# Row sums through a spare PSUM bank, adjacency in sixteen paced transfers, and masks and maxima at other rows

## The edit

- Each 256 KB adjacency transfer becomes four of 64 KB, with rows of 512 B. In the body the second, third and fourth of them wait for gathered rows 8, 10 and 12 of the head.
- In tiles 0 to 3 the partial sums of a head lie in PSUM bank 1, in tiles 8 to 11 in bank 3; the last of the 16 sums goes to `acc`. VectorE waits for the fourth copy of `wcomb` before the tiles begin.
- The mask comes ahead of the second `choose_place`, behind row 6.
- In tiles 4 to 7 the row maximum moves from behind row 0 to behind row 2, and the choice, the graph pieces and `add_head` change places with it. `norm_stats` comes behind row 2 in all tiles.

```diff
--- before.py
+++ after.py
@@ -321,9 +321,12 @@
             sp.dma_start(wq_s[:], wq).then_inc(ld_late, 16)
             sp.dma_start(wo_s[:], wo.rearrange("(h d) n -> d h n", d=D)).then_inc(ld_late, 16)
 
-            def load_part(g, c):
-                cols = slice(c * BANK, (c + 1) * BANK)
-                sp.dma_start(adj_s[:, cols], adj_v[:, g, cols]).then_inc(adj_part[c], 16)
+            def load_part(g, c, t=None, h=None):
+                for i in range(QUADS):
+                    if i and t is not None:
+                        sp.wait_ge(row_in[2 * i + 6], nth(t, h) * 16)
+                    cols = slice(c * BANK + i * P, c * BANK + (i + 1) * P)
+                    sp.dma_start(adj_s[:, cols], adj_v[:, g, cols]).then_inc(adj_part[c], 16)
 
             sp.wait_ge(adj_free, 1)
             sp.dma_start(adj_s, adj_v[:, 1, :]).then_inc(adj_in, 16)
@@ -335,14 +338,14 @@
                 for c in range(QUADS):
                     if pieces == MH:
                         sp.wait_ge(mask_made, 2 * QUADS * t + c + 1)
-                        load_part(2 * t + 3, c)
+                        load_part(2 * t + 3, c, t, c)
                     if c == 1 and first:
                         sp.wait_ge(res_ready, t)
                         sp.dma_start(out_v[:, t - 1, :], x1[:, t - 1, :]).then_inc(out_done, 16)
                 if pieces == MH and first < 6:
                     for c in range(QUADS):
                         sp.wait_ge(mask_made, 2 * QUADS * t + QUADS + c + 1)
-                        load_part(2 * t + 4, c)
+                        load_part(2 * t + 4, c, t, GH + c)
 
             over_tiles(sp, T, body)
             sp.wait_ge(res_ready, NT)
@@ -1087,7 +1090,7 @@
             def mask_quarter(g, par, c):
 
                 cols = slice(c * BANK, (c + 1) * BANK)
-                dve.wait_ge(adj_part[c], g * 16 - 16)
+                dve.wait_ge(adj_part[c], (g - 1) * 16 * QUADS)
                 nc.vector.tensor_scalar(mask[par][:, cols], adj_s[:, cols], 0.0, MASKED, ALU.is_le,
                                         ALU.mult).then_inc(mask_made, 1)
 
@@ -1137,17 +1140,20 @@
 
             def combine(t, h, k):
 
-                to = acc[:, h % SUMS, :]
+                total = acc[:, h % SUMS, :]
+                bank = 1 if t < 4 else 3 if 8 <= t < 12 else None
+                part = total if bank is None else bank_s[bank][:, 0:2 * D]
                 dve.wait_ge(row_in[k], nth(t, h) * 16)
                 if k == 0:
-                    if not (isinstance(t, int) and t == 0 and h < SUMS):
+                    if t or h >= SUMS:
                         dve.wait_ge(kv_ready, nth(t, h) - (SUMS - BUFFERS))
                     if weighed[0]:
                         dve.wait_ge(dve_step, weighed[0])
-                    ins = nc.vector.tensor_scalar(to, rows[:, k, :], wgt[:, h, k:k + 1], None, ALU.mult)
+                    ins = nc.vector.tensor_scalar(part, rows[:, k, :], wgt[:, h, k:k + 1], None, ALU.mult)
                 else:
                     dve.wait_ge(*done[0])
-                    ins = nc.vector.scalar_tensor_tensor(to, rows[:, k, :], wgt[:, h, k:k + 1], to, ALU.mult, ALU.add)
+                    ins = nc.vector.scalar_tensor_tensor(total if k == TOPK - 1 else part, rows[:, k, :],
+                                                         wgt[:, h, k:k + 1], part, ALU.mult, ALU.add)
                 if k % 4 == 3:
                     ins.then_inc(row_free, 1)
                     done[0] = (row_free, nth(t, h, RING_PARTS, k // 4) + RING_PARTS)
@@ -1355,6 +1361,7 @@
             graph_start(1, 0)
             dve.wait_ge(sim_done, 1)
             choose_a(0, 1)
+            dve.wait_ge(wc_done, 4)
             settle(T)
             restart()
 
@@ -1373,37 +1380,56 @@
                     g = 2 * t + (2 if h < GH else 3)
                     chunks = chunks_of(first, h - 2) if first or h > 1 else 0
                     split_max = chunks > 2
+                    late_max = chunks == 2
                     combine(t, h, 0)
                     if split_max:
                         row_max_half(t, h - 2, chunks, 0)
+                    elif late_max:
+                        if choose:
+                            choose_first(t, h + 2)
                     elif chunks:
                         row_max(t, h - 2, chunks)
                     combine(t, h, 1)
                     if split_max:
                         row_max(t, h - 2, chunks)
+                    elif late_max:
+                        if choose:
+                            choose_place(h + 2, 0)
                     elif h < pieces:
                         graph_piece(t, h, (0,))
                     combine(t, h, 2)
-                    if h < pieces:
+                    if late_max:
+                        row_max(t, h - 2, chunks)
+                    elif h < pieces:
                         graph_piece(t, h, (1,))
+                    if h == (2 if first else 5) and nxt:
+                        norm_stats(x1[:, t + 1, :])
                     combine(t, h, 3)
-                    if first or h > 2:
+                    if late_max:
+                        if h < pieces:
+                            graph_piece(t, h, (0,))
+                    elif first or h > 2:
                         add_head(t, h - 3, chunks_of(first, h - 3))
                         if h == 2:
                             dve.sem_inc(res_ready, 1)
                     combine(t, h, 4)
-                    if choose:
+                    if late_max:
+                        if h < pieces:
+                            graph_piece(t, h, (1,))
+                    elif choose:
                         choose_first(t, h + 2)
-                    if h == (2 if first else 5) and nxt:
-                        norm_stats(x1[:, t + 1, :])
                     combine(t, h, 5)
-                    if choose:
+                    if late_max:
+                        add_head(t, h - 3, chunks_of(first, h - 3))
+                        if h == 2:
+                            dve.sem_inc(res_ready, 1)
+                    elif choose:
                         choose_place(h + 2, 0)
                     combine(t, h, 6)
+                    if masks:
+                        mask_quarter(g, int(h < GH), h % GH)
                     if choose:
                         choose_place(h + 2, 1)
-                    if masks:
-                        mask_quarter(g, int(h < GH), h % GH)
                     combine(t, h, 7)
                     if follow:
                         index_match(t, h + 1)
```

## The computation

```python
def gnn(x, adj, W, a, gamma, beta):            # x 2048 x 128, 4 heads of 32
    h = (x @ W).reshape(n, heads, head_dim)
    e = src[:, :, None] + dst.T[None, :, :]
    e = jnp.where(e > 0, e, ALPHA * e)
    e = jnp.where(adj[:, None, :] > 0, e, NEG_INF)
    out = jnp.einsum('nhm,mhd->nhd', softmax(e), h).reshape(n, 128)
    return (out - mu) / jnp.sqrt(var + LN_EPS) * gamma + beta

def ffn(x, Wq_pk, pk_keys, Wq, keys_table, values_table, Wo):     # 8 heads of 128
    q = (x @ Wq).reshape(b, n, HEADS, DIM) * DIM ** (-0.5)
    kv_scores, indices = _pk(x, Wq_pk, pk_keys)                   # 16 of 128*128 per head
    k = jnp.einsum('bnhk,bnhkd->bnhd', kv_scores, keys_table[ind])
    v = jnp.einsum('bnhk,bnhkd->bnhd', kv_scores, values_table[ind])
    attn = softmax(where(causal, jnp.einsum('bihd,bjhd->bhij', q, k), neg))
    return jnp.einsum('bhij,bjhd->bhid', attn, v) ... @ Wo

x = x + gnn(layernorm(x), adj, ...)
x = x + ffn(layernorm(x), ...)
```

## The kernel as it stood

| | |
|---|---|
| time, median of 3 runs | 2715.93 us (2713.76 to 2716.53) |
| the profiled execution | 2712.6 us, span 2710.8 us |
| GpSimd (POOL) busy | 2006.0 us, 74% |
| VectorE (DVE) busy | 2233.2 us, 82% |
| TensorE (PE) busy | 1849.9 us, 68%, mean granted clock 0.764 |
| ScalarE (ACT) busy | 1253.4 us, 46% |
| chain that ended last | POOL 40%, issue 26%, DMA 15%, DVE 10%, PE 6% |

### One profiled run, no edit

How to read it: one execution, slowest core, us unless ns; L and a number is a source line. 1 busy time by engine, 2 the same in 40 slices (tenths; PEclk the granted TensorE clock), 3 DMA queues, 4 the chain that set the end, 5 groups by cost and what they waited for, 6 DMA issues and landing times.

```text
span 2710.8 us, 36938 instructions
## 1 busy us (share of the span) xinstructions
PE 1849.9 (68%) x8974; PEld 1403.0 (52%) x9094; DVE 2233.2 (82%) x8408; ACT 1253.4 (46%) x2708; POOL 2006.0 (74%) x2056
## 2 busy tenths in 40 slices
PE   7677777877778878888645455455455666665666
PEld 5455555655556667666434344344344454454454
DVE  5888888888888888888878887887888888888884
ACT  5455555546556565665543232332333433333333
POOL 2777777777777777777777777777777777777774
PEclk8567777667777787787767777777777788788778
DMA  3433434444343444333333333333333333333332
GB/s 91 119 113 115 118 115 115 117 116 115 115 118 114 115 114 118 114 104 105 105 105 106 104 105 105 104 105 105 106 105 106 103 105 106 103 106 104 106 105 65
DMA packets 111790, 292.60 MB, mean 108 GB/s; under 512 B 34160, under 2 KB 37872, under 8 KB 111216
## 3 DMA queue, kind: packets, MB, share of 16 engines
q0 software_dynamic: 98304, 268.57, 34.6%
q1 hardware_dynamic: 13008, 21.59, 2.6%
q10 hardware_dynamic: 288, 0.28, 0.0%
HBM read 289.25 MB, written 1.05 MB: 107 GB/s over the span
## 4 chain that ended last, share of the span: by engine, by line
POOL 40%; issue 26%; DMA 15%; DVE 10%; PE 6%; ACT 2%; POOLq 1%; DVEq 0%; ACTq 0%; PEldq 0%
POOL rows L372 40%; DMA rows<-kv,idx 14%; DVE acc L1150 6%; PE p_c L829 1%; PE p_o L866 1%; PE p_x L788 1%; DVE best L1183 1%; PE p_s L855 1%; PE p_c L756 1%; DVE idx L1245 0%; ACT k_t L462 0%; DVE v L1102 0%; PE p_c L843 0%; ACT pt L456 0%; ACT prob L495 0%
## 5 line engine op out<-in xcount | busy, mean ns | idle before, releaser
L372 POOL DMA_INDIRECT rows<-kv,idx x2048 | 1985.7, 970 | 652.3 <-issue 612.1
L1150 DVE SCALAR_TENSOR_TENSOR acc<-rows,wgt,acc 128x256 f32<-128x256 f32 x1920 | 924.0, 481 | 369.7 <-DMA rows<-kv,idx 348.2
L788 PE MATMUL p_x<-cst,prob 128*128 128x128 f32 x1280 | 281.3, 381 | 377.4 <-DVE x L1295 283.0
L866 PE MATMUL p_o<-pt,v 128*128 128x128 f32 x2560 | 463.9, 348 | 25.0 <-ACT pt L456 25.0
L866 PEld LDWEIGHTS p_o<-pt,v 128*128 128x128 f32 x2560 | 426.3, 255 | 58.8 <-ACT pt L456 58.8
L456 ACT ACTIVATE pt<-p_x 128x512 f32<-128x512 f32 x560 | 324.7, 599 | 280.6 <-PE p_x L788 278.6
L788 PEld LDWEIGHTS p_x<-cst,prob 128*128 128x128 f32 x1280 | 224.7, 201 | 394.4 <-issue 390.7
L855 PE MATMUL p_s<-k_t,q_t 128*128 128x512 f32 x640 | 337.7, 661 | 20.9 <-ACT k_t L444 2.1
L829 PEld LDWEIGHTS p_c<-k_t,pt 128*128 128x128 f32 x1920 | 309.1, 246 | 71.2 <-ACT pt L456 64.9
L829 PE MATMUL p_c<-k_t,pt 128*128 128x32 f32 x1920 | 309.9, 319 | 41.8 <-ACT pt L456 41.6
L495 ACT ACTIVATE prob<-p_s,neg_max 128x1024 f32<-128x1024 f32 (+1 forms) x224 | 193.5, 870 | 105.0 <-DVE neg_max L1278 104.4
(11 more groups left out here) (177 smaller groups left out, 2606.8 us busy)
## 6 DMA issues: line engine op xcount, KB each, us to landing
rows<-kv,idx POOLq DMA_INDIRECT x2048, 2.8
v<-adj SPq DMA_DIRECT2D x56, 256.0 KB, 3.3
v<-adj SPq DMA_DIRECT2D x2, 1024.0 KB, 6.3
out<-x SPq DMA_DIRECT2D x16, 64.0 KB
x<-x SPq DMA_DIRECT2D x2, 384.0 KB, 4.8
rows<-wqpk SPq DMA_DIRECT2D x1, 512.0 KB, 10.6
rows<-keys SPq DMA_DIRECT2D x1, 512.0 KB, 12.5
wq_s<-wq SPq DMA_DIRECT2D x1, 512.0 KB, 12.2
```

Of the source, the lines that this page charges most:

```text
L372: nc.gpsimd.indirect_dma_start(out=rows[:, k, :], out_offset=None, in_=kv, in_offset=bass.IndirectOffsetOnAxis(ap=idx[:, h, k:k + 1], axis=0),
L788: last = nc.tensor.transpose(bank[:, i * P:(i + 1) * P], source[:, (4 * g + i) * P:(4 * g + i + 1) * P], ident)
L866: blocks(prob, 4 * chunks, lambda m, block_t: nc.tensor.matmul(p_o[:, 0:P], v[:, m, h % MH, :], block_t, start=(m == 0), stop=(m == 4 * ch ...
L1150: ins = nc.vector.scalar_tensor_tensor(to, rows[:, k, :], wgt[:, h, k:k + 1], to, ALU.mult, ALU.add)
```

## A guess before measuring

The prediction took GpSimd's unbroken chain of 2048 indirect gathers to bound the kernel. Its only counted gain, 12 us from shorter transfers, gave 2715.9 - 12 = 2704 us, with a range of 2688 to 2722 us.

## Measured

The edit saved 0.57% of the run time.

| | before | changed |
|---|---|---|
| time, median | 2714.85 us | 2698.27 us (2697.62 to 2701.03, 4 runs) |
| ratio | | 0.9943, 95% interval 0.9929 to 0.9957 |
| span of the profiled execution | 2710.8 us | 2696.3 us |
| POOL busy | 2006.0 us | 1987.1 us |
| DVE busy | 2233.2 us | 2235.8 us |

The account below looks back on a forecast made before the run.

Parts of the forecast that it names:

- The bound: Whole kernel: GpSimd's 2048 gathers set the end, busy 1985.7 us plus 612.1 us between them; VectorE's row sums trail.
- with adjacency transfers running: Up to 1160 us: transfers lengthen gathers, losing about 25 us; cutting each into four wins half, 12 us.
- the row sums in PSUM act on VectorE: Partial sums in PSUM: they affect only VectorE, which has 0.18 us of slack for each sum.
- A tenth or two each: Later maximum and earlier mask: only VectorE work moves; may shift which gather meets a fast VectorE operation, by that much.
- nothing is won there: Tiles 8 to 11: GpSimd is already at 1.25 us a gather, so PSUM row sums gain nothing.
- The later maximum, taken as work of VectorE only: Moved row maximum: shifts only VectorE work, perhaps changing which gather meets a fast operation, a tenth or two.
- The size: Whole kernel: a gain of 12 us, half of the about 25 us lost over the 1070 us up to 1160.

## Review

### Why the prediction held in direction and range, and failed in its cause

The kernel became 16.6 us faster mainly because the row sums of tiles 0 to 3 no longer read two tensors from SBUF. A gather that began while such a row sum was under way was held up by it. With the PSUM bank for the partial sums as the only edit the kernel took 2700.04 us, ratio to before 0.9943 (0.9922 to 0.9964), the same as the whole change; with everything but that bank it took 2706.14 us, ratio 0.9971 (0.9957 to 0.9985). "Stretch" below is the time by which gathers exceed 0.945 us each.

- **The bound.** The prediction said that GpSimd sets the end: 2048 gathers one after the other, at 1.25 us when undisturbed, and a loss only where a gather lasts longer. That held for the kernel before. The gain is in the gathers: 1985.7 us of busy time before, 1966.8 after, and the span fell by 14.5 us, with tiles 0 to 3 shorter by 15.9 us, where the stretch fell from 21.0 to 5.1 us.
- **The step that failed: "with adjacency transfers running" some 25 us are lost to the transfers, and cutting each transfer into four pieces halves it, 12 us.** The loss was read as the transfers' because gathers were longer in the stretches that had them (62 against 64 gathers in 80 us), and because one gather of 1.53 us began 1.1 us after a transfer's issue. Both had another neighbour. With the transfers made whole again the kernel took 2699.53 us, ratio to before 0.9949 (0.9931 to 0.9967), against 0.9943 (0.9929 to 0.9957) with the pieces, and tiles 0 to 3 took 644.7 us against 644.1. In tiles 4 to 6 the pieces ran too, and the stretch of tiles 4 to 7 stayed nearly as it was (19.6 us, then 18.7). And in the trace of the kernel before, 48 gathers began within 3.3 us of a whole transfer's issue with none of VectorE's row sums, masks, index matches or picks in their first 0.3 us: none was more than 0.003 us too long. The long gather of 1.53 us had on VectorE, in the timeline of the kernel before:

```profile
602.60 0.61 DVE L1224 TENSOR_TENSOR hot<-posx,iota 128x864 uint16<-128x864 uint16 x1
...
603.12 0.49 DVE L1150 SCALAR_TENSOR_TENSOR acc<-rows,wgt,acc 128x256 f32<-128x256 f32 x1
603.51 0.61 DVE L1229 TENSOR_TENSOR hot<-hot,pidx 128x864 uint16<-128x864 uint16 x1
604.03 0.49 DVE L1150 SCALAR_TENSOR_TENSOR acc<-rows,wgt,acc 128x256 f32<-128x256 f32 x1
```

  The gather started at 603.41 us, within a row of four operations that each read two tensors from SBUF and followed each other without a pause until 604.52 us. It was 0.58 us too long.
- **The second miss: "the row sums in PSUM act on VectorE" and only use up its slack.** They are the main cause of the outcome, by what they do to GpSimd. From 80 to 720 us a gather that had a row sum running 0.1 us after its start was 0.11 us longer on average (105 gathers), and 0.00 us with the total in PSUM (53 gathers). It is the read: in two kernels that leave out the running total, once with the added input from PSUM and the result written to SBUF, once with both inputs from SBUF and the result in PSUM, such a gather was 0.00 us (55 gathers) and 0.11 us (65 gathers) longer, and tiles 0 to 3 took 645.4 and 652.5 us. This is what the Trainium skill states (SBUF — State Buffer, section "Who interferes with whom"): two SBUF inputs of VectorE contend with a GpSimd instruction that reads SBUF. The traces agree; here the gather is the one that is held.
- **"A tenth or two each" for the moved mask.** The size was about right, 0.17 us before and 0.21 us with PSUM alone for each gather that had a mask running 0.1 us after its start, but it was left out of the sum. Beside PSUM the place of the masks and of `norm_stats` was worth 5.9 us in tiles 0 to 3 (650.6 us with PSUM alone, 644.7 with these added). How they share it was not run; by the gathers that met a mask (21 at 0.21 us, then 6 at 0.11 us) the mask has about 3.7 us, and one idle gap of 1.67 us that was gone has 1.4 us. All of the change but PSUM gave 0.9971 (0.9957 to 0.9985), and in tiles 0 to 3 10.4 us where PSUM alone gave 9.4 and both together 15.9: the parts don't add up, as they remove in part the same stretches.
- **Tiles 8 to 11: "nothing is won there".** Nearly so. They hold no adjacency transfer and no mask and went from 644.6 to 642.0 us, with the stretch from 5.7 to 3.3 us; PSUM alone gave 642.8.
- **The later maximum, taken as work of VectorE only.** It cost, by what moved with it. In tiles 4 to 7 VectorE delivered the indices of three heads late: of one after it stood 5.36 us at the maximum, waiting for TensorE, and of two after it stood 5.82 and 6.03 us at the choice, now behind row 0, waiting for ScalarE's copy of the similarities. With a fourth gap, whose cause is open, GpSimd's idle gaps made 5.3 us. With the maximum and the work around it back in place the kernel took 2693.03 us, ratio 0.9923 (0.9904 to 0.9942), against 0.9943 (0.9929 to 0.9957), and tiles 4 to 7 took 653.8 us in place of 663.1. By the medians the change gave back about 5 us of what it won; the two intervals overlap.
- **The size.** The forecast was 12 us, the measurement 16.6, and that they are close is luck. The loss up to 1160 us was not 25 us: the stretch of the 842 gathers before it adds up to 34.9 us. None of it was shown to be the transfers'. Tiles 0 to 3 got back 15.9 us by other means, and tiles 4 to 7, whose row sums stay in SBUF, got back 0.9 us of stretch and lost 5.3 us to gaps.

### What to carry to other kernels

Where GpSimd issues indirect gathers without a pause and bounds the kernel, look at the gathers' own lengths, and lay VectorE's timeline over the long ones: here it was an operation under way at the gather's start that held it, and no transfer was seen to. A free PSUM bank for the running total of a two-input sum removes that meeting although VectorE gets no faster; one input in PSUM is enough. Moving VectorE's work about is not free merely because VectorE is not the bound: see first when the inputs of the moved piece are there, and when the indices, or whatever the bounding engine waits for, would be ready.

### What the runs showed of the hardware

- A gather of 128 rows took 0.942 to 0.95 us and 0.30 us to the next when nothing met it. When a two-input row sum in SBUF was running at its start, it grew by the rest of that operation less about 0.13 us (0.38 us left: 0.25 longer; 0.30 us left: 0.17 longer). A row sum that began less than 0.04 us before the gather, or just after it, cost nothing (38 gathers of 80 to 720 us before, 0.00 us; the 67 that met an older one have 0.17 us).
- How often they meet depends on phase. In tiles 8 to 15 of the kernel before the row sums read SBUF twice as well, yet 128 gathers took about 161 us: only 12 of 484 gathers from 1410 to 2020 us, and 50 of 509 from 2037 to 2680 us, had a row sum running 0.1 us after their start, against 105 of 496 from 80 to 720 us.
- Cutting 256 KB transfers into 64 KB ones raised the packets of that queue from 13008 to 37200 and its share of the engines only from 2.6% to 2.8%, and neither the cut nor the pacing changed the time measurably (ratio to before 0.9949 with whole transfers, 0.9943 with pieces).
